# A state-space layer with a mixture of experts: C split on 48 partitions, norm steps on VectorE, the residual added by an identity product

## The edit

C's first 8 rows are no longer split where they lie (16 partitions x 480 elements); they go through DRAM once, come back on 48 partitions (segment and row) with 80 elements each, are split there, and are stored and loaded as three rows in place of 24. The block-diagonal layout in DRAM and its zeroing are gone. Of the small steps of the two layer norms GpSimd keeps only the powers; the sum with epsilon, the bias and the scale plus one are made by VectorE. The residual is added on TensorE: a product of the identity with the residual (512 columns) opens the accumulation of the output projection, whose weights now hold the residual scale. The addition that VectorE did is dropped; ScalarE copies the sum from PSUM to SBUF (VectorE does so for the last two windows).

```diff
-        cs = sb("cs", [NST, PARTS, SPW * BS])
-        cdg = sb("cdg", [P, 2, CP0 * BS])
+        cs = sb("cs", [NST, SPW * BS])
+        cq = sb("cq", [SPW * CP0, PARTS, BS])
+        c3 = sb("c3", [PARTS, 2, CP0 * BS])
...
+            def load_cq(v):
+                sp.wait_ge(st_c0, 16 * (v + 1))
+                at_least(sp, st_cd, 16 * v)
+                sp.dma_start(cq[:, 0, :], c0_d[v]).then_inc(ld_cq, 16)
+
+            def store_cd(v):
                 sp.wait_ge(cs_split, 2 * (v + 1))
-                for part in range(PARTS):
...
+                sp.dma_start(cd_d[v].rearrange("k r c -> r k c"), cq[:]).then_inc(st_cd, 16)
...
-            def ln_pool(v, part):
...
+            def ln_power(v, k):
+                if k == 0:
+                    pool.wait_ge(ln_eps, v)
                     at_least(pool, xx_made, v)
                     at_least(pool, xn_ready, v)
...
+                pool.tensor_tensor(lnp[:, k, :], lnp[:, 6 + k, :], neghalf_e[:], ALU.pow).then_inc(ln_small, 1)
...
             def split_c(v):
-                pool.wait_ge(cs_ready, v + 1)
-                at_least(pool, st_cd, 16 * PARTS * v)
+                pool.wait_ge(ld_cq, 16 * (v + 1))
                 for part in range(1, PARTS):
-                    src = cs[:, part - 1]
-                    pool.tensor_tensor(cs[:, part], src, upper_half(src), ALU.subtract).then_inc(cs_split, 1)
+                    src = cq[:, part - 1]
+                    pool.tensor_tensor(cq[:, part], src, upper_half(src), ALU.subtract).then_inc(cs_split, 1)
...
-            def out_pool(o):
-                pool.wait_ge(st2_done, o + 1)
-                pool.tensor_tensor(ve2[:], mv2[:, :, 1], eps_ln, ALU.add).then_inc(rstd2_done, 1)
-                pool.tensor_tensor(nmean2[:], mv2[:, :, 0], minus4[:], ALU.mult).then_inc(rstd2_done, 1)
-                pool.wait_ge(rstd2_done, 4 * o + 1)
+            def out_power(o):
+                pool.wait_ge(ve2_made, o + 1)
                 pool.tensor_tensor(rstd2[:], ve2[:], neghalf_e[:], ALU.pow).then_inc(rstd2_done, 1)
-                pool.wait_ge(rstd2_done, 4 * o + 3)
-                pool.tensor_tensor(nbias2[:], nmean2[:], rstd2[:], ALU.mult).then_inc(rstd2_done, 1)
...
+            def evac_x1(o):
+                act.wait_ge(op_done, o + 1)
+                act.copy(xxr[:].rearrange("p i m -> p (i m)"), bank(PA)).then_inc(x1_done, 1)
...
+                if s == 2 and out_ and w < NWIN - 1:
+                    evac_x1(o)
...
+            def ln_bias(v):
+                dve.wait_ge(ln_small, LNK * v)
+                dve.scalar_tensor_tensor(out=lnp[:, 2:4, :], in0=mv[:, :, 0].unsqueeze(1).to_broadcast([P, 2, TILES]),
+                                         scalar=-1.0, in1=lnp[:, 0:2, :], op0=ALU.mult, op1=ALU.mult).then_inc(ln_made, 1)
+                dve.tensor_scalar(lnp[:, 4, :], lnp[:, 0, :], 1.0, None, ALU.add).then_inc(ln_made, 1)
...
+                if s == 2 and v2 < NWIN:
+                    ln_bias(v2)
+                if s == 3 and 0 <= o < NWIN - 2:
+                    out_bias(o)
                 if S == 0:
                     make_xc(1, 0)
-                elif s == 2 and out_ and w < NWIN - 1:
-                    add_out(o)
...
+                if i0 == 0:
+                    if o < NWIN - 1:
+                        pe.wait_ge(ld_xx, 16 * (o + 1))
+                    else:
+                        pe.wait_ge(xx_made, NWIN)
+                    pe.matmul(bank(bk), ident[:], residual(o)[0][:].rearrange("p i m -> p (i m)"),
+                              start=True, stop=False)
                 for i in range(i0, i1):
                     for hf in range(H):
                         ins = pe.matmul(ps[:, bk, i * P:(i + 1) * P],
                                         yg[:, o % 2, hf].rearrange("p b t -> p (b t)")[:, i * P:(i + 1) * P],
-                                        wT[:, 16 + hf, :], start=(hf == 0), stop=(hf == H - 1))
+                                        wT[:, 16 + hf, :], start=False, stop=(i == TILES - 1 and hf == H - 1))
```

More of the change, by code:

```diff
@@ L22 @@
 RING = 3
-LNK = 6
+LNK = 2
 EPS_LN, EPS_RMS = 1e-5, 1e-6
@@ L84, in mamba_moe @@
         c_d = dram("c_d", (NWIN, SPW, NP, BS))
-        cdg_d = dram("cdg_d", (2, SPW, PARTS * CP0, CP0, BS))
+        c0_d = dram("c0_d", (NWIN, SPW * CP0, BS))
+        cd_d = dram("cd_d", (NWIN, PARTS, SPW * CP0, BS))
         b0_d = dram("b0_d", (NST, B))
@@ L94, in mamba_moe @@
         ones_w = sb("ones_w", [P, P])
-        ones_b = sb("ones_b", [PARTS * CP0, P], BF16)
+        ones_b = sb("ones_b", [PARTS, P], BF16)
         wT = sb("wT", [P, 18, P])
@@ L110, in mamba_moe @@
         minus4 = sb("minus4", [P, TILES])
-        nmean2 = sb("nmean2", [P, TILES])
         nbias2 = sb("nbias2", [P, TILES])
@@ L202, in mamba_moe @@
         ld_cc = [sem(f"ld_cc{r}") for r in range(RING)]
-        ld_cd = [sem(f"ld_cd{r}") for r in range(2)]; st_cz = sem("st_cz"); st_cd = sem("st_cd")
+        ld_cd = [sem(f"ld_cd{r}") for r in range(2)]; st_c0 = sem("st_c0"); ld_cq = sem("ld_cq"); st_cd = sem("st_cd")
         st_b = sem("st_b"); st_c = sem("st_c"); st_b0 = sem("st_b0"); st_xx = sem("st_xx")
@@ L211, in mamba_moe @@
         rs_s = sem("rs_s"); da_zero = sem("da_zero")
-        ln_stat = sem("ln_stat"); ln_small = sem("ln_small"); xx_made = sem("xx_made"); xn_ready = sem("xn_ready")
+        ln_stat = sem("ln_stat"); ln_small = sem("ln_small"); ln_eps = sem("ln_eps"); ln_made = sem("ln_made"); xx_made = sem("xx_made"); xn_ready = sem("xn_ready")
         xT_done = sem("xT_done"); xnT_ready = sem("xnT_ready")
@@ L230, in mamba_moe @@
         last_root = sem("last_root"); h2_last = sem("h2_last"); op_done = sem("op_done"); x1_done = sem("x1_done"); st2_done = sem("st2_done")
-        rstd2_done = sem("rstd2_done"); h2_ready = sem("h2_ready"); h2T_done = sem("h2T_done")
+        rstd2_done = sem("rstd2_done"); ve2_made = sem("ve2_made"); out_made = sem("out_made"); h2_ready = sem("h2_ready"); h2T_done = sem("h2T_done")
         h2T_ready = sem("h2T_ready"); lg_done = sem("lg_done"); lg_ready = sem("lg_ready")
@@ L635, in _ @@
                 sp.dma_start(xxr[q * GRID:(q + 1) * GRID, :, :], xq[q, WIN - 3:WIN - 3 + GRID]).then_inc(ld_x1, 16)
[L638 to L641, removed]
             def store_xx(v):
@@ L653, in store_c @@
                 sp.wait_ge(cs_ready, v + 1)
+                sp.dma_start(c0_d[v].rearrange("(s n) c -> n s c", n=CP0),
+                             cs[0:CP0].rearrange("p (s c) -> p s c", c=BS)).then_inc(st_c0, 16)
                 sp.dma_start(c_d[v].rearrange("s n c -> n s c"),
[L655 to L658, removed]
-                sp.wait_ge(cs_split, 2 * (v + 1))
-                for part in range(PARTS):
[L661 to L664, removed]
+                             cs[CP0:NST].rearrange("p (s c) -> p s c", c=BS)).then_inc(st_c, 16)
+            def load_cq(v):
[3 more added lines that the diff above has]
+            def store_cd(v):
+                sp.wait_ge(cs_split, 2 * (v + 1))
+                sp.dma_start(cd_d[v].rearrange("k r c -> r k c"), cq[:]).then_inc(st_cd, 16)
             def spread_b(S):
@@ L675, in load_cd @@
                 at_least(sp, cb_done, 2 * (S - 1))
-                sp.wait_ge(st_cd, 16 * PARTS * (w + 1))
-                sp.dma_start(cdg[0:PARTS * CP0, S % 2, :],
-                             cdg_d[w % 2, s].rearrange("k n c -> k (n c)")).then_inc(ld_cd[S % 2], 16)
+                sp.wait_ge(st_cd, 16 * (w + 1))
+                sp.dma_start(c3[:, S % 2, :],
+                             cd_d[w, :, CP0 * s:CP0 * (s + 1), :].rearrange("k n c -> k (n c)")).then_inc(ld_cd[S % 2], 16)
             def spread_cp(S):
@@ L732, in _ @@
             spread_cp(0)
+            load_cq(0)
+            store_xx(1)
+            store_cd(0)
             load_cd(0)
-            store_xx(1)
             for S in range(NSEG):
                 w, s = place_of(S)
+                if s == 3 and w + 1 < NWIN:
+                    load_cq(w + 1)
                 if S + 2 < NSEG:
@@ L747, in _ @@
                 if s == 2 and w + 1 < NWIN:
+                    store_c(w + 1)
                     store_b(w + 1)
                 if s == 4 and w + 1 < NWIN:
-                    store_c(w + 1)
+                    store_cd(w + 1)
                 if s == 3 and w + 2 < NWIN - 1:
@@ L774, in _ @@
             a1, nmean = lnp[:, 4, :], lnp[:, 5, :]
-            def ln_pool(v, part):
-                if part == 0:
-                    pool.wait_ge(ln_stat, v + 1)
+            def ln_power(v, k):
+                if k == 0:
+                    pool.wait_ge(ln_eps, v)
                     at_least(pool, xx_made, v)
                     at_least(pool, xn_ready, v)
[L781 to L797, removed]
+                pool.tensor_tensor(lnp[:, k, :], lnp[:, 6 + k, :], neghalf_e[:], ALU.pow).then_inc(ln_small, 1)
             def ln_pool_first():
@@ L862, in root @@
```

(85 more changed lines are left out.)

## What the kernel has to compute

```python
x1 = x + _L0_attn_ref(_layernorm(x), ...)      # attn_ref(y) = y + scale * (x_ssm * silu(gate)) @ W_out.T
x2 = x1 + _L0_ffn_ref(_layernorm(x1), ...)     # 16 experts, argmax gate, capacity 256
...
def step(h, inp):                              # inside _L0_attn_ref, for each token t
    dA_t, dB_t, x_t, C_t, t = inp
    h = h * dA_t + dB_t * x_t[:, :, None]
    nrm = jnp.sqrt(jnp.sum(h * h, axis=(1, 2), keepdims=True))
    fac = jnp.minimum(20.0 / (nrm + 1e-08), 1.0)
    h = jnp.where(t % 10 == 0, h * fac, h)
    y = jnp.einsum('bdn,bn->bd', h, C_t) + D_param * x_t
    return (h, y)
...
scale = jax.nn.sigmoid(residual_scale) * 0.5
```

## Where the time went without the edit

| | |
|---|---|
| time, median of 3 (lowest to highest) | 716.01 us (713.73 to 718.12) |
| the profiled execution: time, span | 715.92 us, 714.2 us |
| busy share of the span: TensorE, VectorE, ScalarE, GpSimd | 87%, 78%, 72%, 83% |
| busy from 200 to 300 us: TensorE, VectorE, ScalarE, GpSimd | 93.04, 93.22, 91.69, 96.70 us |
| granted clock of TensorE from 100 to 500 us | 1.00 |
| chain that ended last: GpSimd, issue, TensorE, VectorE | 56%, 21%, 13%, 4% |
| GpSimd's small steps (128x4 or 128x8, no power), mean | 192 to 204 ns |
| GpSimd's power of 128x4 (one square root), mean | 1011 to 1016 ns |

### Profiler output for the unedited kernel

How to read it: one execution, slowest core, us unless ns; L and a number is a source line. 1 busy time by engine, 2 the same in 40 slices (tenths; PEclk the granted TensorE clock), 3 DMA queues, 4 the chain that set the end, 5 groups by cost and what they waited for, 6 DMA issues and landing times.

```text
span 714.2 us, 12866 instructions
## 1 busy us (share of the span) xinstructions
PE 622.2 (87%) x4108; PEld 483.8 (68%) x4108; DVE 557.1 (78%) x892; ACT 517.3 (72%) x1011; POOL 591.9 (83%) x411
## 2 busy tenths in 40 slices
PE   8589988989989898998989899899989972997674
PEld 6237666857767775776778677677777762887664
DVE  6568899999999999999999999989989966222221
ACT  3799989899989989998998999899787320021110
POOL 5278999999999999999999999998999930766654
PEclk9889999999999999999999999999999985799788
DMA  5241623244245434524543442364334015345430
GB/s 140 84 163 50 190 94 119 87 137 162 70 147 170 125 100 124 161 70 147 169 124 106 118 156 73 114 170 124 117 88 154 23 45 155 99 144 182 127 120 25
DMA packets 60753, 85.21 MB, mean 119 GB/s; under 512 B 14321, under 2 KB 40214, under 8 KB 60686
## 3 DMA queue, kind: packets, MB, share of 16 engines
q1 hardware_dynamic: 57176, 78.05, 35.8%
q0 software_dynamic: 2560, 6.08, 2.8%
q10 hardware_dynamic: 950, 0.27, 0.2%
HBM read 72.27 MB, written 12.32 MB: 118 GB/s over the span
## 4 chain that ended last, share of the span: by engine, by line
POOL 56%; issue 21%; PE 13%; DVE 4%; DMA 2%; another core or an unknown queue 2%; POOLq 1%; ACTq 0%; ACT 0%; DVEq 0%; SPq 0%
POOL h L832 27%; POOL h L846 18%; PE ps L586 4%; PE ps L573 4%; POOL u L819 3%; POOL cs L857 2%; POOL fac L862 2%; POOL lnp L793 1%; POOL rstd L869 1%; PE ps L1633 1%; PE ps L553 1%; DMA b0b<-b_d 1%; POOLq L33 1%; PE ps L546 1%
## 5 line engine op out<-in xcount | busy, mean ns | idle before, releaser
L1357 DVE TENSOR_TENSOR_SCAN h<-ps,h 128x902 f32<-128x902 f32 x204 | 320.0, 1609 | 22.8 <-ACT ps L973 14.7
L832 POOL TENSOR_TENSOR h<-u,scr 128x1280 f32<-128x1280 f32 x104 | 283.4, 2742 | 2.9
L1749 PEld LDWEIGHTS ps<-h,ident 128*128 128x128 f32 x1632 | 226.3, 191 | 21.6 <-issue 17.8
L1749 PE MATMUL ps<-h,ident 128*128 128x160 f32 x1632 | 232.7, 301 | 1.0 <-issue 0.5
L1083 ACT ACTIVATE z<-dtb,asc 128x240 f32<-128x240 f32 (+3 forms) x432 | 201.6, 537 | 0.1
L973 ACT ACTIVATE ps<-z 128x820 f32<-128x820 f32 (+1 forms) x208 | 137.7, 687 | 29.8 <-DVE h L1357 26.1
L846 POOL TENSOR_TENSOR h<-h,scr 128x1280 f32<-128x1280 f32 (+1 forms) x52 | 138.0, 2655 | 0.7 <-DVE h L1373 0.7
L1408 DVE TENSOR_TENSOR h<-h,ps 128x640 f32<-128x640 f32 (+1 forms) x155 | 87.9, 578 | 0.2
L1633 PE MATMUL ps<-xnT,wT 128*128 128x488 f32 x144 | 70.9, 603 | 0.0
L983 ACT ACTIVATE sqb<-h 128x208 f32<-128x208 f32 x102 | 44.9, 441 | 24.8 <-DVE h L1357 22.0
L388 POOL DMA_INDIRECT z<-rows_d,gidx x32 | 33.1, 1034 | 34.8 <-DVE gidx L494 25.3
(11 more groups left out here) (202 smaller groups left out, 813.6 us busy)
## 6 DMA issues: line engine op xcount, KB each, us to landing
scr<-b_d SPq DMA_DIRECT2D x52, 640.0 KB, 4.8
scr<-c_d SPq DMA_DIRECT2D x52, 320.0 KB, 4.8
z<-in_L_ffn_w_dram SPq DMA_DIRECT2D x32, 256.0 KB
cdg<-cdg_d SPq DMA_DIRECT2D x52, 60.0 KB
xx_d<-xx SPq DMA_DIRECT2D x8, 256.0 KB, 2.0
xxr<-xx_d SPq DMA_DIRECT2D x8, 256.0 KB, 2.7
rows_d<-h2b SPq DMA_DIRECT2D x16, 120.0 KB, 2.1
rows_d<-xxr SPq DMA_DIRECT2D x16, 120.0 KB, 2.2
```

The lines of the kernel that those rows point to most:

```text
L832: pool.tensor_tensor(hr[:, hf * RH:(hf + 1) * RH, 1:SLOT].rearrange("p (n b) t -> p n b t", b=B), us.unsqueeze(1).to_broadcast([P, NST, B, ...
L1357: dve.tensor_tensor_scan(hs, region(G)[:, 0:(r1 - r0) * SLOT], hs, 0.0, ALU.mult, ALU.add).then_inc(gscan, 1)
L1749: pe.matmul(ps[:, YB, 0:H * BS], ident[:], hr[:, :, n * B:(n + 1) * B, 0:SEG], start=(n == 0), stop=False)
```

## Forecast, written ahead of the run

Bound: GpSimd, with VectorE's chain setting the pace in about half the segments. Net 1.14 - 0.3, about +0.85 us in seven windows (+6), +1.1, +1, -0.5 to -1: about +7, so 722.5 us, range 714 to 728.

## On the chip

The edit cost 20.1% of the run time.

The changed kernel takes 858.66 us (median of 10, 856.06 to 861.70) against 715.45 us before: ratio 1.2006, 95% interval 1.1983 to 1.2030. It is 143 us slower, where 7 us were forecast. The profiled execution has a span of 861.2 us and a mean granted clock of 0.882 (before: 714.2 us and 0.950).

What follows compares the result with a forecast made beforehand.

Steps and rivals of the forecast that it cites:

- five new small steps, about 0.1 us each: VectorE, per window: small norm steps taken over from GpSimd, about 0.1 us each, set against GpSimd's relief.
- Relieving GpSimd gains little: Fourth segment: about 2.9 us less GpSimd work per window, but VectorE nearly as late; credited 0.3 us per window.
- The identity product enters the chain of the norm: TensorE, third segment: about 1.14 us in seven windows, +1.1 in the last window's, +1 in the last projection.
- The strongest way to the other side: If GpSimd's lateness carries between segments, 2.9 us return in seven windows against 1.14 paid: 705 us; faster by over 1%: 0.10.

## Review

### Why the prediction was wrong

**The main cause.** The change gave VectorE small steps whose tensors all lie in SBUF, and such a step stands still while GpSimd runs through a row of products that follow each other without a pause. Three steps of a window, the biases of the second and the first norm and the first norm's sum with epsilon, took 9.49, 5.63 and 2.83 us, where each takes about 0.16 us when it is not held. In the whole run these three groups are busy for 66.6 + 39.6 + 17.1 = 123.3 us, of which 24 steps at 0.16 us would be 3.8: about 119 us are waiting. They stand between VectorE's reduction and the restart of the state, so the waiting enters the chain that bounds the loop. With the small steps put back on GpSimd, and all else of the change kept, the kernel took 720.4 us in place of 858.7.

**That it is the operand, and GpSimd.** A spare step of 128x4 elements added to the kernel before took 140 ns with one operand in PSUM and 716 ns (median) with both in SBUF, at the same place. Moved to where GpSimd has just begun its row, the step with both in SBUF took 8.2 us, and eight of them made the kernel 75 us slower. In the changed kernel, with one operand of the three long steps moved to PSUM, each fell to 0.16 to 0.17 us and the time to 767.5 us; there the step behind the first norm's bias, from SBUF to SBUF, took over the waiting (5.36 us, seven times). The Trainium skill, page "SBUF — State Buffer", section "SBUF: two separate sides", says that VectorE and GpSimd share one pair of SBUF ports as an exclusive lock, which goes to whichever starts first: a GpSimd instruction, or a VectorE instruction in a two-port mode or with two SBUF inputs (the latter only against a GpSimd instruction that reads SBUF). The trace agrees on who is held (9.49 us with two SBUF inputs, 0.16 us with one in PSUM). The same section says that the holder keeps the pair for its whole instruction; here the wait went on beyond one instruction, over four of GpSimd's in a row, and the measurement decides.

**The step that failed** is the term "five new small steps, about 0.1 us each", half a microsecond in a window. The prediction gave no row for it, and three of the five measured some 18 us in a window (9.49 + 5.63 + 2.83). The profile of before could not price it directly, for in the segment loop every VectorE step with two tensor operands had one of them in PSUM; the groups' names show it (scans, products with C, restart and gates all read a PSUM tile). One place of the old trace fits the conflict, though nothing isolates it: in the opening, GpSimd's product of 128x488 took 1.61 us in place of 1.21 while VectorE multiplied SBUF tiles (32.74 to 33.37 us).

**The rest of the loss.** Held steps leave TensorE without work: its granted clock was 0.53 in a stretch of 4.6 us without products, and 0.68 in the sums of states that followed, which took 6.69 us in place of 4.51. VectorE's wait for the product that closes these sums rose from 1.9 to 24.0 us over the run. About 119 us of held steps, 22 of this and 6 of the identity product make the 147 us between the two profiled spans (861.2 and 714.2). That they make it exactly is partly luck, for other waits moved too: VectorE's wait ahead of the reduction rose from 4.8 to 19.3 us, the one ahead of the restart fell from 14.2 to 9.3. That held steps alone bring such a surcharge is shown by the spare steps at the start of GpSimd's row: they were busy for 65.5 us and the kernel took 75 us more, with a mean granted clock of 0.909 in place of 0.950 and a wait for the closing product of 13.5 us in place of 1.9. How the surcharge divides among these waits was not isolated.

**What was right, and what was luck.** Relieving GpSimd gains little, since VectorE is nearly as late: the split steps fell from 977 to 313 ns, and the kernel with identity product and split (720.4 us) is no faster than the one with the identity product alone (720.5 us); GpSimd waited 31.0 us for VectorE instead of 19.8. The identity product enters the chain of the norm in each third segment: it took 1.13 us in the changed kernel, the reduction's wait for TensorE rose from 0.43 to 1.28 us, and alone it made the kernel 6 us slower, ratio 1.0086 (1.0062 to 1.0109). The forecast had 1.14 us for it in each of seven windows and 2.1 us at the end, some 10 us, and took 0.3 us per window, some 2 us, back for the relief. Both terms were too large. That the kernel with the small steps back on GpSimd came out 6 us slower, near the 7 us forecast for the whole change, is thus in part luck. The strongest way to the other side was that the 2.9 us per window by which GpSimd is relieved come back, for 705 us. The part of it that the split gives (1.3 us per window) brought nothing back; the whole relief without held steps was not run.

**The relief made the hold longer.** At the place of the second norm's bias the spare step cost nothing in the kernel before, since GpSimd came to it at the end of a row (the step took 0.14 to 0.77 us). In the changed kernel GpSimd waits for VectorE's reduction and starts its row as that ends, so the step behind the reduction meets the whole row: 9.48 to 9.49 us in seven of seven windows. The relief is enough to put GpSimd ahead there: with the identity product alone it did not wait for the reduction of the fourth segment in any of the seven windows with such a step, and with the split beside it, it waited in all seven (0.28 to 0.31 us in six, 1.96 in the last). In the changed kernel it waited 2.2 to 3.2 us, for there the hold in the segment before makes VectorE late as well; how much each adds was not taken apart.

### What to carry to other kernels

Before a small step moves from GpSimd to VectorE, look where its tensors lie: beside a GpSimd that works in long rows, a VectorE step with all tensors in SBUF can cost what is left of the row (up to 9.5 us here), not its own 0.16 us; with one operand in PSUM the four steps tried here cost their own time (0.14 to 0.17 us). A VectorE step that is long for its size and has no idle time ahead of it may be a held one: lay the timelines of both engines side by side and see whether the ends agree. In such a pair, the phase of the two engines decides the price, so a place that is free in one version need not be in the next.

### What the runs showed of the hardware

- A VectorE step of 128x4 elements was held for 7.9 to 9.5 us over up to four GpSimd instructions that followed each other without a pause. In the changed kernel such steps were let in where GpSimd stopped to wait (340.63 us), but also ahead of the split steps on 48 partitions (319.43 us) and at a pause of 0.07 us between two products (355.49 us); the spare step in the kernel before was let in ahead of a power of 8x1 that followed without a pause (271.61 us). What makes such a place open is not settled.
- A step with one tensor operand can be held too: SBUF to SBUF, 128x4 in fp32, 5.36 us. The statistics of the norm (128x128, SBUF to SBUF, 0.27 us each) ran beside GpSimd's products at their usual length, and copies of 128x4 from SBUF to PSUM took 0.15 us.
- The profile counts the held time as busy: VectorE's share of the span stayed at 78% in both kernels.
